# Convolution of an adaptive-norm attention and FFN kernel: products over (4 phases of position, 32 channels), and its output turned on VectorE

**Trace summary.** One profiled execution on the slowest core, in us unless ns is written; L12 is line 12 of the kernel. 1 busy time (PEld: TensorE's weight loads), 2 busy tenths in 40 slices (PEclk: granted clock), 3 DMA queues, 4 the chain that ended last, 5 costly groups with the idle time before them and its releaser, 6 DMA issues. The chain is left out here.

```text
span 877.6 us, 17925 instructions
## 1 busy us (share of the span) xinstructions
PE 859.6 (98%) x6758; PEld 667.3 (76%) x6758; DVE 665.3 (76%) x1022; ACT 657.9 (75%) x1098; POOL 589.1 (67%) x473
## 2 busy tenths in 40 slices
PE   9998899999999999999999999999999999899998
PEld 4355678888888888888888888888888888677776
DVE  2723888888888888888888888888888888877644
ACT  4476778888888888888898889888988898762341
POOL 1224877887788778877887688868886766661342
PEclk9999999999999999999999999999999999999999
DMA  9953532212121202121212121213121111421112
GB/s 372 363 169 120 163 117 75 80 37 68 27 83 33 74 23 84 35 72 24 86 37 72 26 85 37 74 25 85 37 73 25 26 25 25 161 86 49 60 50 72
DMA packets 30628, 70.94 MB, mean 81 GB/s; under 512 B 4248, under 2 KB 10152, under 8 KB 26960
## 3 DMA queue, kind: packets, MB, share of 16 engines
q1 hardware_dynamic: 30240, 69.41, 25.3%
q10 hardware_dynamic: 304, 0.40, 0.1%
HBM read 48.30 MB, written 4.20 MB: 60 GB/s over the span
## 5 line engine op out<-in xcount | busy, mean ns | idle before, releaser
L957 DVE SCALAR_TENSOR_TENSOR acc<-bank,wo_scale,acc 128x512 f32<-128x512 f32 x512 | 369.8, 739 | 65.5 <-PE bank L1255 63.3
L602 ACT ACTIVATE bank<-bank,scale 128x512 f32<-128x512 f32 x384 | 236.9, 660 | 40.7 <-PE bank L1212 32.8
L1211 PE MATMUL bank<-hT_hi,w 128*128 128x512 f32 x640 | 258.6, 404 | 1.6 <-DVE hT_lo L818 1.6
L1212 PE MATMUL bank<-hT_lo,w 128*128 128x512 f32 x640 | 250.1, 391 | 0.0
L1254 PE MATMUL bank<-ctx_hi,wo 128*128 128x512 f32 x496 | 195.3, 394 | 2.3 <-DVE acc L957 1.9
L1255 PE MATMUL bank<-ctx_lo,wo 128*128 128x512 f32 x496 | 193.9, 391 | 0.0
L425 POOL TENSOR_TENSOR work<-work,con 128x512 f32<-128x512 f32 x128 | 174.5, 1373 | 9.6 <-DVE work L910 2.5
L1211 PEld LDWEIGHTS bank<-hT_hi,w 128*128 128x128 f32 x640 | 120.1, 188 | 43.0 <-issue 6.6
L415 POOL TENSOR_TENSOR work<-work,con 128x512 f32<-128x512 f32 x90 | 116.2, 1291 | 50.1 <-ACT work L611 50.1
L1212 PEld LDWEIGHTS bank<-hT_lo,w 128*128 128x128 f32 x640 | 120.4, 188 | 21.6
L1254 PEld LDWEIGHTS bank<-ctx_hi,wo 128*128 128x128 f32 x496 | 93.1, 188 | 28.9 <-DVE acc L957 7.5
(11 more groups left out here) (147 smaller groups left out, 1248.2 us busy)
## 6 DMA issues: line engine op xcount, KB each, us to landing
acc<-in_x_taps SPq DMA_DIRECT2D x12, 1040.0 KB, 7.3
w<-in_qw SPq DMA_DIRECT2D x48, 256.0 KB, 3.9
work<-plain_k SPq DMA_DIRECT2D x64, 128.0 KB, 2.3
work<-work SPq DMA_DIRECT2D x64, 128.0 KB, 2.3
wo_land<-in_wo SPq DMA_DIRECT2D x8, 1024.0 KB, 5.1
wo_land<-in_x_taps SPq DMA_DIRECT2D x4, 1040.0 KB, 5.9
acc<-in_xT SPq DMA_DIRECT2D x4, 1024.0 KB, 7.2
out_x<-acc SPq DMA_DIRECT2D x7, 512.0 KB, 3.3
```

The costliest lines, as they stand in the source:

```text
L602: nc.scalar.activation(q_bank[h][:, :], q_bank[h][:, :], ACT.Copy, scale=scale_of(n // BLOCKS, C_Q + h, kt)).then_inc(q_scaled, 1)
L957: nc.vector.scalar_tensor_tensor(out=at, in0=(s_bank, v_bank)[k % 2][:, :], scalar=wo_scale[:, bass.ds(g * PARTS + KT * h + k, 1)], in1=at ...
L1211: nc.tensor.matmul(dst[:, :], at, hi, start=kt == 0, stop=False, skip_group_check=kt > 0)
L1212: return nc.tensor.matmul(dst[:, :], at, lo, start=False, stop=True, skip_group_check=kt > 0)
```

**Starting point.**

| | before |
|---|---|
| time, median of 3 runs (lowest to highest) | 879.47 us (879.37 to 879.64) |
| the profiled execution, own time | 879.62 us |
| the profiled execution, span | 877.6 us |
| PE busy | 859.6 us, 98% of the span |
| PE weight loads busy | 667.3 us, 76% |
| DVE busy | 665.3 us, 76% |
| ACT busy | 657.9 us, 75% |
| POOL busy | 589.1 us, 67% |
| HBM read | 48.30 MB |
| granted PE clock | 1.00 of full speed |

**Task.**

```python
# x: (64, 32, 512): 64 batches, 32 channels, 512 positions; taken as (2048 tokens, 512) by the projections
out = lax.conv_general_dilated(x, weight, window_strides=(1,), padding=[(4, 4)],
        dimension_numbers=('NCH', 'OIH', 'NCH'), feature_group_count=4)     # 9 taps, 4 groups of 8 channels
h = out + einsum('nd,od->no', c, c_weight)[:, :, None] + bias[None, :, None]
q, k, v = (_dequant_matmul(h, qw, scales) ...)      # contraction over the 512 positions of h
x = x + attention(q, k, v) @ w_o                    # 32 query heads, 8 KV heads
x = x + ffn(cond2(x))
```

**Patch.** The input is now stored once, padded, with (position modulo 4, channel) on the 128 partitions. The weights are a 128x384 matrix prepared on the host, and a tile takes 3 fp32 products with K = M = 128 and 512 columns. The output of a tile has (position modulo 4, channel) on the partitions and (batch, position / 4) along the row. VectorE adds the bias from PSUM, and turns the tile by one 32x32 block transpose in SBUF; ScalarE and VectorE take high and low part from there, through a strided view. The rows of the projection weights are permuted on the host to match. The transposes on TensorE are gone, as is ScalarE's bias pass. The loads of the input come in five groups without waits for buffers, the first weights of the projections are loaded between them, and the setup work is spread otherwise over the tiles.

```diff
-FOLD = 4
-FOLDS = -(-TAPS // FOLD)
-RAW = 4
+PHASES = 4
+XP = XW // PHASES
+FOLDS = -(-(TAPS + PHASES - 1) // PHASES)
+ALONE = 8
...
-        h_tile = [acc[:, 7168 + 512 * s:7680 + 512 * s] for s in range(2)]
-        LAYERS, SPREADS = FOLDS * 8 + BATCH + 3 * P + 3 + 2 * MIX, P + MIX * BATCH
+        h_tile = [acc[:, 6240 + 512 * s:6752 + 512 * s] for s in range(2)]
+        h_turned = [acc[:, 7264:7776], acc[:, 0:512]]
...
-        raw = [acc[:, r * BPT * XW:(r + 1) * BPT * XW] for r in range(RAW - 1)]
-        raw.append(wo_land)
+        raw = [acc[:, XW * t:XW * (t + 1)] if t < 12 else wo_land[:, XW * (t - 12):XW * (t - 11)]
+               for t in range(TILES)]
+        LOADS = ((0, 1), (1, 4), (4, 8), (8, 12), (12, 16))
...
-        def ktn(ap):
-            return ap.rearrange("p (k t n) -> p k t n", k=KT, t=1)
+        def conv_bank(t):
+
+            return q_bank[t % REP] if t < ALONE else (v_bank, s_bank)[t % 2]
+
+        def of_tile(part, t):
+
+            return part[:, :].rearrange("p (k t b o) -> p k t b o", k=KT, t=TILES, b=BPT)[:, :, t, :, :]
+
+        def turned_h(t):
+            return h_turned[t % 2].rearrange("p (b k o) -> p k b o", b=BPT, k=KT)
...
-            load_tile(0, 0)
-            load_tile(1, 1)
-            for t in range(2, RAW):
-                sp.wait_ge(x_in[t - 2], 16)
-                load_tile(t, t)
+            def load_x(g):
+
+                first, end = LOADS[g]
+                to = acc[:, XW * first:XW * end] if end <= 12 else wo_land[:, 0:XW * (end - first)]
+                sp.dma_start(to, a["x_phases"][:, XW * first:XW * end]).then_inc(x_in[g], 16)
+
+            load_x(0)
+            load_x(1)
+            sp.wait_ge(x_in[0], 16)
+            sp.dma_start(scale[:, :, :].rearrange("p c k -> p (c k)"), a["scales"]).then_inc(scale_in, 16)
+            load_x(2)
+            sp.wait_ge(x_in[1], 16)
...
+            for c in range(CHUNKS):
+                load(0, c)
+            load_x(3)
+            load_x(4)
             sp.dma_start(wo_scale[:, :], a["wo_scale"]).then_inc(wo_scale_in, 16)
-            sp.dma_start(scale[:, :, :].rearrange("p c k -> p (c k)"), a["scales"]).then_inc(scale_in, 16)
-
-            for t in range(RAW, TILES):
-                sp.wait_ge(conv_done, t - RAW + 1)
-                load_tile(t, t % RAW)
-                if t == RAW:
-                    load(0, C_K)
-                if t < RAW + REP:
-                    load(0, C_Q + t - RAW)
-                if t == RAW + REP:
-                    load(0, C_V)
...
+            sp.wait_ge(hT_ok, TILES)
             load_xT(0)
...
-            def bias_h(t, s):
-                act.wait_ge(conv_done, t + 1)
-                act.wait_ge(cbias_ok, 4)
-                used(act, ht_done, t - 1)
-                nc.scalar.activation(h_tile[s], (q_bank[s] if t < 2 * RAW else s_bank)[:, :], ACT.Identity,
-                                     bias=cbias[:, bass.ds(t, 1)]).then_inc(h_ok, 1)
-
-            def hT_high(t, s):
+            def hT_high(t):
                 act.wait_ge(ht_done, t + 1)
-                nc.scalar.activation(
-                    hT_hi[:, :].rearrange("p (k t n) -> p k t n", k=KT, n=P)[:, :, bass.ds(t, 1), :],
-                    ktn((q_bank[2 + s] if t < 2 * RAW else v_bank)[:, :]), ACT.Identity).then_inc(hT_hi_ok, 1)
-
-            def four_tiles(i, between=()):
-                for r in range(RAW):
-                    bias_h(RAW * i + r, r % 2)
-                    if r or not isinstance(i, int) or i:
-                        hT_high(RAW * i + r - 1, (r - 1) % 2)
-                    if r < len(between):
-                        between[r]()
-
-            four_tiles(0, (gelu_1, gelu_2, exp_att))
-            four_tiles(1)
+                nc.scalar.activation(of_tile(hT_hi, t), turned_h(t), ACT.Identity).then_inc(hT_hi_ok, 1)
+
+            for t in range(ALONE):
+                hT_high(t)
+                if t == 0:
+                    gelu_1()
+                if t == 1:
+                    gelu_2()
+                if t == 3:
+                    exp_att()
...
+                for i, (n, c, kt) in enumerate(AMID[t - ALONE]):
+                    if i == 2:
+                        hT_high(t)
...
-            for b in range(BPT):
-                nc.vector.tensor_scalar(cbias[b * 32:(b + 1) * 32, :], per_tile(s_bank[:, 0:64], b),
-                                        su["fb"][b * 32:(b + 1) * 32, :], None, ALU.add).then_inc(cbias_ok, 1)
-
-            def hT_low(t, s):
+            nc.vector.tensor_scalar(cbias[:, :], s_bank[:, 0:BATCH], su["fb"], None, ALU.add).then_inc(cbias_ok, 1)
+
+            def bias_h(t):
+
+                dve.wait_ge(conv_done, t + 1)
+                dve.wait_ge(cbias_ok, 1)
+                used(dve, ht_done, t - 1)
+                nc.vector.tensor_tensor(
+                    h_tile[t % 2].rearrange("p (b n) -> p b n", b=BPT), conv_bank(t)[:, :].rearrange("p (b n) -> p b n", b=BPT),
+                    cbias[:, BPT * t:BPT * (t + 1)].rearrange("p (b o) -> p b o", o=1).to_broadcast([P, BPT, P]),
+                    ALU.add).then_inc(h_ok, 1)
+
+            def turn_h(t):
+
+                dve.wait_ge(h_ok, t + 1)
+                used(dve, hT_ok, t - 1)
+                nc.vector.transpose(h_turned[t % 2], h_tile[t % 2]).then_inc(ht_done, 1)
+
+            def hT_low(t):
                 dve.wait_ge(hT_hi_ok, t + 1)
-                at = [part[:, :].rearrange("p (k t n) -> p k t n", k=KT, n=P)[:, :, bass.ds(t, 1), :]
-                      for part in (hT_hi, hT_lo)]
-                nc.vector.tensor_tensor(at[1], ktn((q_bank[2 + s] if t < 2 * RAW else v_bank)[:, :]), f32(at[0]),
-                                        ALU.subtract).then_inc(hT_ok, 1)
+                nc.vector.tensor_tensor(of_tile(hT_lo, t), turned_h(t), f32(of_tile(hT_hi, t)), ALU.subtract).then_inc(hT_ok, 1)
...
-            four_tiles(0, (lambda: None, lambda: None, softmax_att, att_turned))
-            four_tiles(1, (att_spread, ratios, lambda: mix_weights(0, 1), lambda: mix_weights(2, 3)))
+            between = {3: att_less_max, 4: att_rows, 5: ratios, 6: att_turned, 7: att_spread}
+            for t in range(ALONE):
+                bias_h(t)
+                if t:
+                    hT_low(t - 1)
+                turn_h(t)
+                if t in between:
+                    between[t]()
...
-            for t in range(2 * RAW - 1, TILES):
-                if t == 2 * RAW + 4:
-                    cosine_q(0, 0)
-                if t == TILES - 1:
-                    softmax_sum(0)
-                    softmax_reciprocal(0)
-                    turn_probs(0)
-                    rescale_v(1, 0)
-                hT_low(t, t % 2)
-                if t == 2 * RAW - 1:
-                    mix_weights(4, 5)
-                if t == 2 * RAW:
-                    mix_weights(6, 7)
-                if t == 2 * RAW + 4:
-                    for h in range(1, REP):
+            for t in range(ALONE, TILES):
+                bias_h(t)
+                hT_low(t - 1)
+                turn_h(t)
+                if t < ALONE + 4:
+                    mix_weights(2 * (t - ALONE), 2 * (t - ALONE) + 1)
+                if t == ALONE + 4:
+                    for h in range(REP):
                         cosine_q(0, h)
-                if t == 2 * RAW + 5:
+                if t == ALONE + 6:
                     turn_scores(0)
                     softmax_max(0)
+            hT_low(TILES - 1)
+            softmax_sum(0)
+            softmax_reciprocal(0)
+            turn_probs(0)
+            rescale_v(1, 0)
...
-            pe.wait_ge(convw_ok, 1)
-
-            def convolve(i, r):
-                pe.wait_ge(x_in[r], 16 * (i + 1))
-                dst = q_bank[r % 2] if i < 2 else s_bank
-                for k in range(FOLDS):
-                    for b in range(BPT):
-                        first = b * XW + k * FOLD
-                        last = nc.tensor.matmul(dst[b * SEQ:(b + 1) * SEQ, :], convw[:, k * 32:(k + 1) * 32],
-                                                raw[r][:, first:first + HID], start=k == 0, stop=k == FOLDS - 1)
+            pe.wait_ge(convw_in, 16)
+
+            def convolve(t):
+                pe.wait_ge(x_in[[first <= t < end for first, end in LOADS].index(True)], 16)
+                if t >= REP:
+                    pe.wait_ge(h_ok, t - REP + 1 if t < ALONE else t - 1)
+                window = raw[t].rearrange("p (b x) -> p b x", b=BPT)
+                dst = conv_bank(t)[:, :].rearrange("p (b n) -> p b n", b=BPT)
+                for g in range(FOLDS):
+                    last = nc.tensor.matmul(dst, convw[:, g * P:(g + 1) * P], window[:, :, g:g + P],
+                                            start=g == 0, stop=g == FOLDS - 1)
                 last.then_inc(conv_done, 1)
 
-            def turn_h(t, s):
-                pe.wait_ge(h_ok, t + 1)
-                if t < 2 * RAW:
-                    used(pe, hT_ok, t - 1)
```

(121 more changed lines are left out.)

**Estimate beforehand.** PE was taken to bound the kernel, busy 98% of the span at full clock. A gross gain of about 11 us, less 3 us lost to VectorE and a longer wait, left 7 to 8 us: 872.0 us, between 868.8 and 876.0.

**After the run.** Run time stayed within half a per cent, up by 0.35%.

The change made the kernel slower: 882.58 us (median of 8 runs, 881.94 to 883.58) against 879.58 us for the kernel before beside it (8 runs, 879.37 to 880.62). The ratio is 1.0035, with a 95% interval of 1.0026 to 1.0044. The profiled execution took 883.58 us, with a span of 881.8 us. By their mean granted clock the eight runs of the changed kernel fall in two groups, four at 0.994 (881.94 to 882.49 us) and four at 0.992 (882.67 to 883.58 us), and the profiled one is of the second, 1.0 us above the median.

A forecast was written before the change was run, and what follows sets the result against it.

The forecast's parts named there:

- What goes from TensorE: Convolution tiles on PE: 16 tiles' transposes 8.8 us, convolutions 1.5 us, first input wait about 1 us; gross gain about 11 us.
- VectorE's new work, 2.1 us a tile: Each tile on VectorE: bias, block transpose and low part, 0.7 us each, against PE's 2.6 us a tile.
- a loss of 3 us before tile 8: First eight tiles: VectorE, with some 7 us of setup, falls behind; PE waits for the mix's spread, 3 us lost.
- what is taken from TensorE before 90 us reaches the end: First 90 us: PE, busy 98% of the span, hardly waits, so its savings reach the end unless another engine stops it.
- The strongest way to a slower kernel: Convolution: K = M = 128 products don't pipeline, 3.2 us a tile; VectorE stops PE 6 us more; 882 us; slower 0.06.
- The wait of about 2 us for the values: After the last tile: its low part precedes softmax and value rescale; the 1.58 us wait becomes about 2 us.

**Why the prediction was wrong.**

It forecast 872.0 us (868.8 to 876.0), 7 to 8 us faster, and gave a slower kernel 6%. The changed kernel took 882.58 us against 879.58 us. The main cause: the change had the kernel 6.3 us ahead at 62 us (6.9 us with the transposes that the kernel before still had to do), but before the scores of step 0 TensorE waits for a chain over GpSimd and VectorE that is no shorter than before, and 3.6 us of the lead went there; 3.2 us went to half-clock stretches at TensorE's waits, and 2.9 us to the steady steps, because the enlarged convolution weights moved the buffers that are allocated behind them. With the old addresses and with the waits filled by dummy products, the changed kernel took 875.93 us, where the kernel before took 879.49 us.

- **What goes from TensorE (transposes 8.8 us, convolutions 1.5 us, start 1 us): right.** The first convolution started 1.5 us earlier, one more tile cost 2.57 us instead of 2.71 us in the first stage, where 2.6 us was forecast, and at the projections beside tile 13 the kernel was ahead by 6.3 us, not counting the transposes of that tile.
- **VectorE's new work, 2.1 us a tile, and a loss of 3 us before tile 8: right in size.** Bias, low part and block transpose took 0.69, 0.68 and 0.70 us, and the lead at the convolution of tile 8 was 3.7 us. But part of the loss was the clock: behind a wait of 1.08 us that convolution took 4.54 us, and at the projection product behind it the lead was down to 2.4 us.
- **The step that failed first: that what is taken from TensorE before 90 us reaches the end unless another engine stops it, with only one wait of about 2 us priced behind tile 8.** The kernel before had waits of 1.50, 1.58, 1.17 and 1.22 us between 68 and 96 us, and the forecast weighed only the second. The first is for a chain that the scores of step 0 need, from the keys over GpSimd (a cosine product, a swap by DMA, a sine product, a sum, four sine products, each behind a cosine product on VectorE). It took 12.05 us before and 12.60 us after, and TensorE's work beside it was already shorter by 1.5 us before. What the change took out of TensorE beside this chain became a wait: 4.92 us instead of 1.50 us. With three of the four last products cut to one sixteenth, the wait was 1.49 us, the half clock came only 22 us later, and the kernel took 878.07 us, 4.5 us less than the changed kernel.
- **What had no term: the clock.** The granted clock stood at half (1.2 GHz instead of 2.4 GHz) for 3.4, 6.7 and 3.4 us around 31, 66 and 93 us, each time right behind or within TensorE's waits (1.08 us; 4.92 us; 2.71 and 2.16 us); score products stood 0.43 us apart instead of 0.22 us. With the waits filled by products of ones the clock stayed at 2.4 GHz and the kernel took 879.4 us, 3.2 us less, or 3.8 us less with the old addresses in both (879.72 and 875.93 us). The Trainium skill, "TensorE: Matmul & The Clock Gate", Part 1, says that the gate sets the rate by how busy the PE has been recently; the trace agrees, with a full clock through 100 us once the array had work in the waits.
- **What had no term either: the steps that the diff doesn't touch.** They took 0.11 us more each. The kernel before with nothing but the two enlarged buffers took 882.86 us instead of 879.4 us; the changed kernel with the other buffers at their old addresses took 879.72 us instead of 882.58 us. The mean pitch of 512-column products (from one start to the next) went with it, 231.5 against 228.4 ns.
- **The strongest way to a slower kernel, as forecast (products of K = M = 128 that don't pipeline, 882 us): not what happened.** The time was close to it for other reasons; the products do pipeline, at 2.57 us for three.
- **The wait of about 2 us for the values, in place of 1.58 us: right in kind, low in size.** It was 2.71 us, with a second of 2.16 us behind it, where the kernel before had 1.17 us.

What is left without the clock drops and with the old addresses shows in the kernel that had both: 3.6 us of the forecast 7 to 8 us at the end. Its lead was 8.2 us at the last projection product before the chain of step 0 (the transposes counted), 4.6 us at the scores of step 0 and 3.5 us at those of step 1. So the chain took 3.6 us, and the stretch behind it, with the waits for the values of step 1, another 1.1 us.

**What to carry to other kernels.**

When work goes from the busiest engine, ask at each later point of the pipeline whether a chain of latency over other engines runs beside that work: there the gain turns into a wait, and the wait can lower TensorE's clock for longer than it lasts. Read this from the existing small waits of the profile (here 1.5 us before the scores of step 0), for they mark the places where the engine has no more slack to give. And when a change resizes a buffer, put the new one behind all others, or time the kernel before with the same sizes: here a change of addresses alone was worth 0.39%.

**What the runs showed of the hardware.**

- The pitch of TensorE's 512-column products depends on where other buffers lie in SBUF. Moving the output weights, their scales and the two parts of the context by 1152 bytes per partition, with the buffers behind them, changed it from 228.3 to 231.5 ns, for products that read none of these buffers too (projections among themselves in the changed kernel: 228.2 to 232.2 ns); moving only the buffers behind the four left it at 228.6 ns. The pitch of 226 or 227 ns became rare in the steady steps (69% before, 8% in the changed kernel). The mechanism stays open. The Trainium skill, "SBUF — State Buffer", section "SBUF: two separate sides", says that PE never waits on anyone at SBUF's ports; the runs don't tell whether the slower pitch is such a wait, but they show that TensorE's pace isn't independent of the layout.
- Dummy products made a kernel faster: 46 products (92 records) more on TensorE, and 3.2 us less time, since the half clock stayed away.
- One of VectorE's cosine products (two inputs in SBUF) took 0.68 us in the kernel before, where GpSimd was idle, and four of them took 6.25 us in the changed kernel, 1.56 us each, where GpSimd's work on SBUF ran beside them:

```profile
60.01 0.68 DVE L910 TENSOR_TENSOR work<-work,con 128x512 f32<-128x512 f32 x1
```

```profile
58.12 6.25 DVE L909 TENSOR_TENSOR work<-work,con 128x512 f32<-128x512 f32 x4
```

The Trainium skill, "GPSIMD Engine Reference", section "Key points", tells of contention with VectorE's instructions with two SBUF inputs; these rows agree.
